# A graph and transformer kernel: the stage behind the last layer put in another order

### What is the reference?

```python
xn = layernorm(x)
gnn = layernorm(xn + gelu(agg + xn @ Wskip + bskip)) * gamma + beta
      # agg: softmax attention over the edges that end in a node, 8 heads
mix = xn
for l in range(4):
    h = layernorm(mix) * g1 + b1;  mix = mix + linear_attention(h)
    h = layernorm(mix) * g2 + b2;  mix = mix + gelu(h @ W1 + b1) @ W2 + b2
x1 = x + gnn + mix
xh = layernorm(x1)
w = xh @ wr + br                      # one weight a row; the top 1561 rows are kept
out = x1 + xh + where(kept, w * (gelu_tanh(xh @ w1 + b1) @ w2 + b2), 0)
```

### What was edited?

The last layer's stage and the stage behind it are reordered. `x` is read again at the end of the last layer's attention, added to `xm` tile by tile in that layer's FFN, and normalised again by ScalarE in place, so the stored copy of the normalised rows (`xn_d`) is gone. `beta` is folded into the last layer's down bias. All 25 pairs of one-hots are made between the steps of the border runs, in memory of their own. The gathered rows of `log` are added by a third matmul with the identity, and ScalarE copies the sums out. The groups then pass through means, GELU and the two layer norms one behind the other, and ScalarE's part for groups 1 to 4 stands inside the loop of the final FFN. TensorE takes the normalised x1 from `first_half`. The output is stored in six parts, the last of two tiles.

```diff
+OUT_PARTS = ((0, 5), (5, 10), (10, 15), (15, 20), (20, 23), (23, 25))
+SUMS_FROM = 16
-        onehots = hg_flat[:, 0:10 * P].rearrange("p (j s n) -> p j s n", j=G, s=2)
-        fl = kv_flat[:, 0:G * TW].rearrange("p (j f) -> p j f", j=G)
-        agg = QWB[:, 0:G * AW]
-        mean = QWB[:, G * AW:G * AW + G * HID]
-        dots = mean.rearrange("p (j f) -> p j f", j=G)
+        fl = hg_flat[:, 0:G * TW].rearrange("p (j f) -> p j f", j=G)
+        agg = kv_flat[:, 0:G * AW]
+        dots = kv_flat[:, 0:G * HID].rearrange("p (j f) -> p j f", j=G)
+        OH_KV = (2 * T * KVW - G * AW) // (2 * P)
+        def onehot(i):
+            flat = kv_flat[:, G * AW + i * 2 * P:G * AW + (i + 1) * 2 * P] if i < OH_KV else QWB[:, (i - OH_KV) * 2 * P:(i - OH_KV + 1) * 2 * P]
+            return flat.rearrange("p (s n) -> p s n", s=2)
...
+        x_in, x_added, xn_ok, skip_in = sem("x_reloaded"), sem("x_added"), sem("x_normalised_again"), sem("skips_reloaded")
...
                 for r in ROWS:
                     sp.dma_start(skip_v[r, g * G:g * G + 2, :], ring[r, 0:2, :]).then_inc(skip_st[0], 16)
                 sp.wait_ge(gp_free, g * G + G)
-                sp.wait_ge(xh_copied, g * G + G)
                 for r in ROWS:
                     sp.dma_start(skip_v[r, g * G + 2:g * G + G, :], ring[r, 2:G, :]).then_inc(skip_st[1], 16)
                 for r in ROWS:
                     sp.dma_start(q_v[r, rows, :], qe[r, rows, :]).then_inc(gp_stored, 16)
                     sp.dma_start(kv_v[r, rows, 0:HID], kvs[r, rows, 0:HID]).then_inc(gp_stored, 16)
                     sp.dma_start(kv_v[r, rows, HID:KVW], kvs[r, rows, HID:KVW]).then_inc(gp_stored, 16)
-                    sp.dma_start(xn_v[r, rows, :], xm[r, rows, :]).then_inc(gp_stored, 16)
+            sp.wait_ge(e_prep, 1)
+            for p in PARTS:
+                sp.dma_start(b2_back[p:p + 1, 0:HID], row(A["L0_gnn_beta"])).then_inc(s_b2, 16)
...
                     sp.wait_ge(m_ok, L + 1)
                     output_weights(L + 1)
                 else:
-                    for i, v in enumerate(("L0_gnn_gamma", "L0_gnn_beta")):
-                        sp.dma_start(vecs[:, i, :], row(A[v]).to_broadcast([P, HID])).then_inc(s_vec, 16)
+                    for r in ROWS:
+                        sp.dma_start(first_half[r, :, :], x_v[r, :, :]).then_inc(x_in, 16)
+                    sp.dma_start(vecs[:, 0, :], row(A["L0_gnn_gamma"]).to_broadcast([P, HID])).then_inc(s_vec, 16)
                     sp.dma_start(vecs[:, 2, :], A["L0_ffn_wr"].rearrange("n a -> a n").to_broadcast([P, HID])).then_inc(s_vec, 16)
                     for s in skip_st:
                         sp.wait_ge(s, len(ROWS) * 16 * NG)
                     for r in ROWS:
-                        sp.dma_start(first_half[r, :, :], xn_v[r, :, :]).then_inc(xn_in, 16)
                         sp.dma_start(second_half[r, :, :], skip_v[r, :, :]).then_inc(skip_in, 16)
                 for i in range(AHEAD):
                     log_stores(EDGES["c", L, i])
                 for i in range(NT):
-                    if L + 1 == LAYERS and i == NT - AHEAD:
-                        sp.wait_ge(at_done, LAYERS * NT)
-                        for r in ROWS:
-                            sp.dma_start(qe[r, :, :], x_v[r, :, :]).then_inc(x_in, 16)
                     log_stores(EDGES["f", L, i])
             log_stores(EDGES["end",])
...
             sp.dma_start(w_big[:, :, :], A["L0_ffn_w1"].rearrange("(c k) n -> k c n", k=128)).then_inc(s_w1, 16)
             sp.dma_start(w_down[:, :, :], A["L0_ffn_w2"].rearrange("(c k) n -> k c n", k=128)).then_inc(s_w2, 16)
-            for g in range(NG):
-                sp.wait_ge(o_ok, g + 1)
+            for first, last in OUT_PARTS:
+                sp.wait_ge(o_ok, last)
                 for r in ROWS:
-                    sp.dma_start(out_v[r, g * G:(g + 1) * G, :], second_half[r, g * G:(g + 1) * G, :]).then_inc(o_st, 16)
-            sp.wait_ge(o_st, len(ROWS) * 16 * NG)
+                    sp.dma_start(out_v[r, first:last, :], second_half[r, first:last, :]).then_inc(o_st, 16)
+            sp.wait_ge(o_st, len(ROWS) * 16 * len(OUT_PARTS))
...
             gp.indirect_dma_start(out=hd[:, :], out_offset=None, in_=log,
                                   in_offset=bass.IndirectOffsetOnAxis(ap=end_i[:, NT:NT + 1], axis=0)).then_inc(hd_in, 16)
-            gp.wait_ge(x_in, STORED)
-            gp.wait_ge(s_vec, 3 * 16)
+            gp.wait_ge(y_done, LAYERS * NT)
+            for i in range(NT):
+                if i >= G:
+                    gp.wait_ge(oh_ps, i - G + 1)
+                gp.indirect_dma_start(out=fl[:, i % G, :], out_offset=None, in_=log,
+                                      in_offset=bass.IndirectOffsetOnAxis(ap=end_i[:, i:i + 1], axis=0)).then_inc(f_run[i % G], 16)
             for g in range(NG):
-                for j in range(G):
-                    i = g * G + j
-                    if g:
-                        gp.wait_ge(f_used, i - G + 1)
-                    gp.indirect_dma_start(out=fl[:, j, :], out_offset=None, in_=log,
-                                          in_offset=bass.IndirectOffsetOnAxis(ap=end_i[:, i:i + 1], axis=0)).then_inc(f_run[j], 16)
-                if g == 0:
-                    gp.wait_ge(y_free, LAYERS * NT)
-                rows = group(qe, g)
-                order.link(gp.tensor_tensor(rows, rows, group(xm, g), ALU.add))
-                gp.tensor_tensor(rows, rows, vecs[:, 1:2, :].to_broadcast([P, G, HID]), ALU.add).then_inc(f_xmx, 1)
-            for g in range(NG):
-                gp.wait_ge(xh_all, g + 1)
+                gp.wait_ge(xhat_ok, g * G + G)
                 gp.tensor_tensor(group(qe, g), group(second_half, g), group(first_half, g), ALU.add).then_inc(xx_ok, 1)
...
                 need(n)
                 aggregate(0, g)
             inv_std(0, 0, NT)
+            mark(nc.vector.tensor_copy(rstd_x[:, :], rstd[:, 0, :]))
+            link(nc.vector.tensor_copy(nmr_x[:, :], nmr[:, 0, :]))
...
-            v.wait_ge(s_b2, len(PARTS) * 2 * 16)
+            v.wait_ge(s_b2, B2_LOADED)
+            last_bias = b2_full[:, (LAYERS - 1) * HID:LAYERS * HID]
+            link(nc.vector.tensor_tensor(last_bias, last_bias, b2_back[:, 0:HID], ALU.add))
...
                 def fed(i):
                     v.wait_ge(y_done, L * NT + i + 1)
+                    if L + 1 == LAYERS:
+                        v.wait_ge(x_added, i + 1)
                     nc.vector.tensor_tensor(xm[:, i, :], psY(i), xm[:, i, :], ALU.add).then_inc(y_free, 1)
                 def fed_stats(i):
...
                         attended(i + AHEAD)
                     def between():
+                        if L + 1 == LAYERS:
+                            v.wait_ge(x_in, STORED)
+                            v.wait_ge(xh_ready, w_f(L, i) + 1)
+                            nc.vector.tensor_tensor(xm[:, i, :], xm[:, i, :], first_half[:, i, :], ALU.add).then_inc(x_added, 1)
                         if i + AHEAD < NT:
                             attended_stats(i + AHEAD)
                         if i:
...
             edges(EDGES["end",])
-            def node_onehots(i):
-                for s in range(2):
-                    n = mark(nc.vector.tensor_scalar(onehots[:, i % G, s, :], iota_row[:, :], key_tile[:, s, i:i + 1], None, ALU.is_equal))
+            def node_onehots(first, last):
+                for i in range(first, last):
+                    for s in range(2):
+                        n = mark(nc.vector.tensor_scalar(onehot(i)[:, s, :], iota_row[:, :], key_tile[:, s, i:i + 1], None, ALU.is_equal))
                 need(n)
-                v.sem_inc(oh_ok, 1)
+                v.sem_inc(oh_ok, last - first)
             v.wait_ge(gn, 13)
-            for i in range(G):
-                node_onehots(i)
+            v.wait_ge(e_state, NB)
+            node_onehots(0, 8)
             v.wait_ge(hd_in, 16)
             last = S[:, 1, T - 1, :]
-            v.wait_ge(e_state, NB)
             mark(nc.vector.tensor_copy(keys[:, 0, :], hd[:, AW:TW]))
             mark(nc.vector.tensor_copy(keys[:, 1, :], last[:, AW:TW]))
             mark(nc.vector.tensor_copy(keys[:, 2, :], ends[:, 0:1].to_broadcast([P, HEADS])))
             link(nc.vector.tensor_copy(keys[:, 3, :], ends[:, 1:2].to_broadcast([P, HEADS])))
             v.sem_inc(b_k, 1)
+            node_onehots(8, 11)
             v.wait_ge(b_t, 1)
             for i, t in enumerate((V2, K2)):
                 for s in range(2):
...
                 n = mark(nc.vector.tensor_copy(F2[:, s * P:(s + 1) * P], M2[:, :].rearrange("h (p s) -> h s p", s=2)[:, s, :]))
             need(n)
             v.sem_inc(b_m, 1)
+            node_onehots(11, 15)
             v.wait_ge(b_f, 1)
             for s in range(2):
                 n = mark(nc.vector.tensor_tensor(fac[:, s, :], keys[:, s, :], bank[6][0:P, s * HEADS:(s + 1) * HEADS], ALU.subtract))
             need(n)
             v.sem_inc(b_d, 1)
```

(245 more changed lines are left out.)

### Where does the old version spend its time?

The page is one execution under the profiler, slowest core; times in us unless marked ns, Lnnn a source line. Parts: engine busy times, 40 slices in busy tenths (PEclk is TensorE's granted clock), DMA queues, the critical chain, the costliest instruction groups (busy, mean ns, idle before and its releaser), DMA issues. The chain is left out here.

```text
span 1949.5 us, 25929 instructions
## 1 busy us (share of the span) xinstructions
PE 1577.7 (81%) x8793; PEld 1280.0 (66%) x8793; DVE 1371.2 (70%) x3124; ACT 907.4 (47%) x2416; POOL 1180.0 (61%) x884
## 2 busy tenths in 40 slices
PE   2898756999976699988756999976649996429998
PEld 1344446999744599984446999744549995219997
DVE  6876877667788866767876667788826655889513
ACT  0115424667543366655424667543336663024443
POOL 0426775778888578787675778887637873721100
PEclk9898978999988899998987999988879997769999
DMA  6576564656765655567564656765975594100002
GB/s 134 166 215 184 145 151 112 160 157 162 191 163 145 159 144 160 162 179 170 132 159 111 161 152 162 195 157 145 202 142 149 158 215 121 42 15 1 1 1 67
DMA packets 216026, 270.31 MB, mean 139 GB/s; under 512 B 119704, under 2 KB 164832, under 8 KB 215895
## 3 DMA queue, kind: packets, MB, share of 16 engines
q0 software_dynamic: 148128, 164.73, 34.6%
q1 hardware_dynamic: 67767, 103.93, 19.6%
HBM read 193.74 MB, written 73.90 MB: 137 GB/s over the span
## 5 line engine op out<-in xcount | busy, mean ns | idle before, releaser
L490 POOL DMA_INDIRECT QWB<-q_tab,dst_i x400 | 534.7, 1337 | 201.6 <-issue 110.0
L497 POOL DMA_INDIRECT KV<-kv_tab,src_i x400 | 531.5, 1329 | 189.6 <-issue 117.0
L1277 PE MATMUL bank<-hT,w_big 128*128 128x125 f32 x4000 | 472.7, 277 | 0.0
L1277 PEld LDWEIGHTS bank<-hT,w_big 128*128 128x128 f32 x4000 | 462.7, 194 | 0.3
L1286 PE MATMUL bank<-w_down,hg 128*125 128x256 f32 x2000 | 454.3, 380 | 0.0
L1286 PEld LDWEIGHTS bank<-w_down,hg 128*125 128x125 f32 x2000 | 367.4, 188 | 50.9
L1119 ACT ACTIVATE hg<-bank,b_mix 128x125 f32<-128x125 f32 x800 | 226.3, 372 | 72.1 <-PE bank L1277 71.5
L1324 PE MATMUL bank<-w_qkv,hT 128*125 128x512 f32 x400 | 205.9, 640 | 0.0
L1261 PEld LDWEIGHTS bank<-ident,xh 125*128 125x128 f32 x500 | 71.1, 147 | 160.9 <-issue 141.0
L1319 PE MATMUL bank<-w_qkv,hT 128*125 128x256 f32 x400 | 117.0, 418 | 68.8 <-DVE qe L796 41.3
L1108 ACT ACTIVATE hT<-bank,ln 128x125 f32<-128x125 f32 x200 | 90.0, 450 | 166.8 <-PE bank L1261 161.6
(11 more groups left out here) (216 smaller groups left out, 2121.5 us busy)
## 6 DMA issues: line engine op xcount, KB each, us to landing
log<-S SPq DMA_DIRECT2D x80, 595.0 KB
QWB<-q_tab,dst_i POOLq DMA_INDIRECT x400
KV<-kv_tab,src_i POOLq DMA_INDIRECT x400, 5.8
log<-S SPq DMA_DIRECT2D x80, 69.1 KB
w_big<-in_L_mix_W SPq DMA_DIRECT2D x4, 1024.0 KB, 9.8
w_down<-in_L_mix_W SPq DMA_DIRECT2D x4, 1024.0 KB, 17.7
kv_tab<-kvs SPq DMA_DIRECT2D x5, 577.5 KB
xm<-in_x SPq DMA_DIRECT2D x5, 560.0 KB
```

What stands on the lines that cost most here:

```text
L490: gp.indirect_dma_start(out=Q[:, b % 2, t, :], out_offset=None, in_=q_tab, in_offset=bass.IndirectOffsetOnAxis(ap=dst_i[:, b * T + t:b * T ...
L497: gp.indirect_dma_start(out=KV[:, b % 2, t, :], out_offset=None, in_=kv_tab, in_offset=bass.IndirectOffsetOnAxis(ap=src_i[:, b * T + t:b * ...
L1277: ins = mm(psH(i, half)[:, k, :], w_big[:, c, (4 * half + k) * 128:(4 * half + k + 1) * 128], columns_in[:, c, :], start=(c == 0), stop=(c ...
```

### How long did it take before?

| stretch, us | TensorE | VectorE | ScalarE | GpSimd | granted clock | where the kernel is |
|---|---|---|---|---|---|---|
| 1500 to 1550 | 50.0 | 31.7 | 31.6 | 40.9 | 1.00 | last layer's FFN |
| 1600 to 1650 | 34.0 | 30.3 | 24.1 | 25.6 | 0.87 | end of the layer, border runs |
| 1650 to 1700 | 24.7 | 40.8 | 4.0 | 33.2 | 0.69 | last stage, groups |
| 1700 to 1750 | 11.9 | 42.2 | 11.3 | 18.9 | 0.62 | last stage, groups |
| 1750 to 1800 | 46.2 | 46.9 | 23.4 | 8.7 | 0.90 | final FFN begins |
| 1800 to 1850 | 50.0 | 28.6 | 23.6 | 5.8 | 1.00 | final FFN |
| 1900 to 1950 | 42.6 | 15.6 | 15.9 | 0.0 | 0.98 | end of the final FFN |

### Faster or slower?

Change in run time: -2.3%.

The changed kernel takes 1910.1 us (median of four runs, 1902.25 to 1915.95) against 1952.95 us before: a ratio of 0.977, 95% interval 0.974 to 0.9799. The profiled execution took 1915.95 us, the longest of the four, with a span of 1914.2 us.

A forecast was written before the change was run, and what follows sets the result against it. The handover from the first one-hot (1653.8 us) to the final FFN (1755.1 us) was taken to bound the end. Starting the FFN 33 us earlier, less 6 us of ScalarE stalls, plus 1 to 2 us from the last store, gave 1925 us, range 1906 to 1943.

The forecast's parts named there:

- the main term: Between the border runs and the final FFN: the FFN starts near 1722 us, 33 us earlier.
- the mean product to fall: VectorE's groups, without GpSimd's large adds: from 3.56 us on average to the 1.48 us of a plain add.
- The adds behind the products: VectorE's adds behind the mean products in the groups: to fall likewise once GpSimd's large adds are gone.
- 7 us lost at the border: Boundary chain: 24 one-hots of 0.45 us between its steps, of which 7 us were expected to show.
- The stage was added up: Groups before the FFN: 8 to 9 us of matmuls, 4 us of means each; five take 60 to 70 or 45 to 50 us.
- The dropped stores at the start bring nothing: Start of the kernel: the stores left out there were claimed to change no time.
- The last layer was taken as unchanged: Last layer: its extra adds were to hide behind its matmuls.
- ScalarE was to hold the FFN by 6 us: Final FFN: ScalarE's new groups, normalising and GELU with table loads between them, stall perhaps 6 us.
- The slower outcome that was feared: Final FFN: ScalarE holds every tile 2 us more, 25 tiles eat the gain, about 1965 us; slower had chance 0.05.
- The finer last store: End of the kernel: the finer last store returns 1 to 2 us.

### Why was the prediction right, and where it missed?

The kernel was forecast at 1925 us and faster, with a range of 1906 to 1943 us; it took 1910.1 us. The direction and the main cause were right. The chain from which the main term was added up was not the one that came, and five smaller terms were off.

**The main cause.** The time from the first one-hot product to the final FFN fell from 101.1 to 59.5 us, and those 41.6 us are the measured gain of 43 us but for terms that nearly cancel. The largest single part is that GpSimd no longer adds while VectorE works on the groups. With GpSimd's ten adds taken out of the old kernel and all else left, the stage took 79.7 us and the kernel 1928.15 us; with ten such adds put back into the changed kernel, it took 81.8 us and the kernel 1934.15 us. Half of the gain, 21 to 22 us, hangs on them. The old kernel's ten mean products and adds took 35.5 us, which is 20.6 us more than ten of 1.49 us, so the long passes account for it. With the sums moved back to VectorE the stage grew by 14.9 us (1923.49 us), with the old order of the groups by 7.6 us (1914.7 us). With the 22.3 us of the adds these make 45 us, over the 41.6, so they overlap in part. What the one-hots made ahead of the groups bring by themselves was not tried.

The prediction took the mean product to fall from 3.56 to 1.48 us, as GpSimd's adds would be gone; it fell to 1.49 us. The profile shows why: an add of VectorE with both inputs in SBUF ended 1.34 to 1.35 us behind the end of the GpSimd add that ran beside it. The Trainium skill, "SBUF — State Buffer", section "Who interferes with whom", says that a VectorE instruction with two SBUF inputs contends with a GpSimd instruction that reads SBUF, and describes the ports they share as locked for a whole instruction. By that rule a VectorE add waits out the GpSimd add, and the trace agrees. The same section lets the order of issue decide which of the two blocks; here a product recorded from 1678.36 us ended behind a GpSimd add recorded from 1679.01 us, so the recorded starts do not tell which of the two waits. The adds behind the products were to fall likewise, and one of the five did not: it takes 4.06 us under GpSimd's add for group 0, shortly before the FFN starts.

**The groups: the number held, its chain did not.** The FFN was to come 33 us earlier after 7 us lost at the border, so some 40 us from the groups, and 41.6 came. The stage was added up as five times three tiles' products, 8 to 9 us a group, and 4 us of means: 60 to 70 us, or 45 to 50 us at the high clock. It took 59.5 us at a mean granted clock of 0.87. In its chain of waits products stand for three groups alone, 9.6, 6.0 and 7.2 us. In place of the others stand the adds and layer norms of groups 0 and 1 on VectorE, 9.0 and 7.7 us, which the sum did not have: in the new order they come ahead of the next group's means. One term was too large and another was missing, so it is partly luck that the sum came out so near. That the FFN starts at 1724 us in the profile, where 1722 was forecast, is chance as well: the first one-hot product came 10 us later there than before.

**The start was taken as nothing; it lost 5 us.** "The dropped stores at the start bring nothing" left out the load that the change adds: VectorE splits the down biases only when `beta` has been loaded behind all table stores. In the waits of the changed kernel, 140 to 165 us, stands
```profile
DVE w_down L695 <- DMA S<-in_L_gnn_beta: 4.5, 1, 4.5
PE bank L1336 <- DVE qe L797: 4.2, 1, 4.2
```
so TensorE waits for VectorE in turn, and the first attention matrix comes at 280.2 us for 274.9 us. The four variants of the changed kernel, which all have that load, reach it at 279.8 to 281.0 us; the old kernel, with GpSimd's adds and without, at 273.1 to 274.9 us. The dropped stores did shorten a wait, GpSimd's for the table stores, from 27.7 to 25.1 us.

**The last layer was taken as unchanged; it gained.** From its attention matrix to its last down-projection it takes 245.7 us, and 243.5 to 244.6 us in the variants with GpSimd's adds put back, the old order of the groups or the sums on VectorE; the old kernel takes 254.0 us, without GpSimd's adds 254.7 us. It holds 25 more adds and 25 more normalisations, which indeed hide behind TensorE: from 1487 to 1637 us TensorE is busy for 149.9 of 150 us. But an edge step ahead of that waits for a log store that stands behind 6.4 MB of reload, and that wait fell from 28.7 to 21.8 us, and TensorE's longest wait with it, from 24.6 to 17.8 us. With x reloaded in the old alternation with the skip rows, in one run, they were 27.6 and 23.5 us again and the stretch 251.4 us. Why that order takes longer, and what the rest of the difference is, stays open.

**The border runs were to lose 7 us and lost 1.8.** The 24 one-hots between the steps there were priced at 0.45 us each, of which 7 us were to show. In the chain of waits they stand for 5.1 us (1.43, 1.65 and 2.04 us), in part in place of steps of TensorE and ScalarE that run beneath them. Against it stands what the prediction left out: GpSimd's first add had fallen on these runs too, and without its adds the old kernel needs 20.4 us there in place of 23.2.

**ScalarE was to hold the FFN by 6 us; it did not in sum.** TensorE waits for ScalarE's rows in the FFN once, 1.4 us, at 1750 us. ScalarE changes its table nine times behind 1640 us, at 1.28 us each, seven of them in the FFN, and catches up, as it is needed for less than half of the time (21.66 of 50 us from 1800 to 1850 us). The Trainium skill, "ScalarE: Activation LUTs", section "What ACT_TABLE_LOAD costs", gives 1283 ns for a load, which the trace has, and 1380 ns of draining on top. Here the load at 1734.63 us starts within 0.02 us of the end of the normalisation ahead of it, and the GELU within 0.02 us of the end of the load, so no second part is seen, and the measurement decides. Against the wait stands what the prediction left out: TensorE was idle for 12.85 us ahead of the old FFN and spent 5.92 us on the first 32 products, which began at a granted clock of 0.50; now it needs 3.57 us at 1.00. The FFN is 0.8 us shorter. The slower outcome that was feared, 2 us more for each of 25 tiles, is not seen; it would have been 50 us, so 1975 us and not the 1965 us that were given.

**The end.** The finer last store was put at 1 to 2 us and returned 3.1: from the last down-projection's start to the end 7.4 us for 10.5. VectorE now treats one tile behind the last product, where it treated five in 2.07 us.

### What carries over to other kernels?

An engine that is off the critical path can still lengthen the one that is on it: where an operation of VectorE takes more than twice what the same shape takes elsewhere (3.56 us for 1.49 us here), look at what GpSimd does in that moment, and price the change by taking only that away. A sum in PSUM that ScalarE drains lets TensorE go on while VectorE is in another pass: with the sums on VectorE TensorE waited 37.2 us for its banks, with ScalarE's copies 16.0 us, and the stage grew by 14.9 us, of which the adds themselves are 10.4. And a load added far from the change's centre, behind a long queue of stores, can come onto the path: one small load of `beta` made VectorE wait 4.5 us, and TensorE 4.2 us behind it. A sum that comes out right is no proof of its terms: read the chain of waits before the next estimate is built on it.

### What was not expected of the hardware?

The order in which the parts of a reload are issued moved the landing of a store behind them by some 6 to 10 us: ScalarE's wait for it was 19.9 to 21.8 us in the four runs with the whole of x first, and 27.6 to 29.7 us in the three with the short loads first and then alternating parts. Of these three only one, with 27.6 us, differs from the others in the order alone. And stretches in which nothing was changed differ between executions: the one from the first to the last attention matrix took 1101.7 to 1113.1 us in the seven profiled runs.
